# Reordering the start of a fused attention and expert kernel: first transposes, constants, weight loads and the second group's norms

### What is the reference?

```python
x = x + attn(layernorm(x))       # x: (8, 8192, 1024)
x = x + ffn(layernorm(x))

def attn(x):                     # 16 heads of 64, 256 features
    q, k, v = x @ Wq + bq, x @ Wk + bk, x @ Wv + bv      # by heads
    q_prime = exp(einsum('bnhd,df->bnhf', q, wq_feat))
    k_prime = exp(einsum('bnhd,df->bnhf', k, wk_feat))
    D_inv = 1.0 / (einsum('bnhf,bhf->bnh', q_prime, k_prime.sum(axis=1)) + 1e-06)
    context = einsum('bnhf,bnhd->bhfd', k_prime, v)
    out = einsum('bnhf,bhfd,bnh->bnhd', q_prime, context, D_inv)
    return out @ Wproj + bproj   # heads joined

def ffn(x):                      # one of 8 experts for each sequence
    e = argmax(x.mean(axis=1) @ Wr + br)
    return relu(x @ W1[e] + b1[e]) @ W2[e] + b2[e]
```

### What was edited?

The sync queue issues the transposes of x0 and x1 behind the loads of x0 and x1 and bk alone; the load of x2 and those behind it follow, and six constants move into slot 3. Wk, Wv and Wq are loaded as four quadrants each with a semaphore of their own; Wv and the features' weights wait until the first two transposes have landed. TensorE waits for the raw quadrants and the transposed x in parts 1 and 2 of slots 0 and 1, and for the combinations in part 6 (for x only in slot 0). VectorE combines Wk ahead of x, and the statistics and norms of x2 to x5 move into slots 0 to 2.

```diff
--- before.py
+++ after.py
@@ -178,9 +178,9 @@
     s_const = sem("s_const")
     s_bk = sem("s_bk")
     s_pconst = sem("s_pconst")
-    s_wk = sem("s_wk_loaded")
-    s_wv = sem("s_wv_loaded")
-    s_wq = sem("s_wq_loaded")
+    s_wk = [sem(f"s_wk_loaded{i}") for i in range(4)]
+    s_wv = [sem(f"s_wv_loaded{i}") for i in range(4)]
+    s_wq = [sem(f"s_wq_loaded{i}") for i in range(4)]
     s_wp = sem("s_wp_loaded")
     s_wc = sem("s_weights_combined")
     s_ms = sem("s_memset")
@@ -307,21 +307,14 @@
         ldxA(1)
         sp.dma_start(out=bkc[:], in_=bk_d.rearrange("(c p) -> p c", p=128),
                      allow_slow_non_contiguous=True).then_inc(s_bk, 16)
-        ldxA(2)
-        sp.dma_start(out=eyef[:], in_=eyef_d[:, :]).then_inc(s_const, 16)
-        sp.dma_start(out=iotap[:], in_=iota_d[:, :]).then_inc(s_const, 16)
-        sp.dma_start(out=rowc[0:1, :], in_=rowc_d[:, :]).then_inc(s_const, 16)
-        sp.dma_start(out=bqc[:], in_=bq_d.rearrange("(c p) -> p c", p=128),
-                     allow_slow_non_contiguous=True).then_inc(s_const, 16)
-        sp.dma_start(out=bvrep, in_=bvr_d[:, :]).then_inc(s_const, 16)
-        sp.dma_start(out=bprep, in_=bpr_d[:, :]).then_inc(s_const, 16)
         tpx(0)
         tpx(1)
+        ldxA(2)
         ldxA(3)
+        tpx(2)
         ldxA(4)
-        tpx(2)
+        tpx(3)
         ldxA(5)
-        tpx(3)
         xq_store(0)
         for T in range(2 * NG):
             g = T // 2
@@ -332,6 +325,14 @@
                 xq_store(g + 1)
             if 6 <= T + 6 < NH:
                 ldxA(T + 6)
+            if T == 3:
+                sp.dma_start(out=eyef[:], in_=eyef_d[:, :]).then_inc(s_const, 16)
+                sp.dma_start(out=iotap[:], in_=iota_d[:, :]).then_inc(s_const, 16)
+                sp.dma_start(out=rowc[0:1, :], in_=rowc_d[:, :]).then_inc(s_const, 16)
+                sp.dma_start(out=bqc[:], in_=bq_d.rearrange("(c p) -> p c", p=128),
+                             allow_slow_non_contiguous=True).then_inc(s_const, 16)
+                sp.dma_start(out=bvrep, in_=bvr_d[:, :]).then_inc(s_const, 16)
+                sp.dma_start(out=bprep, in_=bpr_d[:, :]).then_inc(s_const, 16)
 
         def ldxq(g):
             if g < 2:
@@ -517,14 +518,12 @@
                 if L == 1 and t == 0:
                     act.wait_ge(s_ldxA[1], 16)
                 apply(L, xA[L], t)
-        ln_rstd(2)
-        ln_rstd(3)
         for T in range(T_END + 1):
             for i in range(8):
-                if T == 0 and i == 2:
-                    ln_rstd(4)
-                if T == 1 and i == 2:
-                    ln_rstd(5)
+                if T < 2 and i == 3:
+                    ln_rstd(2 + 2 * T)
+                if T < 2 and i == 7:
+                    ln_rstd(3 + 2 * T)
                 if 37 <= T and T - 37 < NH:
                     L = NH + T - 37
                     if i == 0:
@@ -629,13 +628,17 @@
                     aggr(u, q // 2)
 
         def wcombine(W, s_in):
-            dve.wait_ge(s_in, 16)
+
+            dve.wait_ge(s_in[0], 16)
+            dve.wait_ge(s_in[1], 16)
             c3 = mark(dve.tensor_tensor(W["s3"], W["11"], W["21"], ALU.subtract))
             dve.wait_ge(s_d, c3)
+            dve.wait_ge(s_in[2], 16)
             c1 = mark(dve.tensor_tensor(W["21"], W["21"], W["22"], ALU.add))
             dve.wait_ge(s_d, c1)
             c2 = mark(dve.tensor_tensor(W["s2"], W["21"], W["11"], ALU.subtract))
             dve.wait_ge(s_d, c2)
+            dve.wait_ge(s_in[3], 16)
             dve.tensor_tensor(W["s4"], W["12"], W["s2"], ALU.subtract).then_inc(s_wc, 1)
 
         def xcombine(g, step):
@@ -774,28 +777,29 @@
         for b in range(2):
             dve.memset(V[b][:, :, :, 64:65], 1.0).then_inc(s_ms, 1)
         dve.memset(ones8[:, :], 1.0).then_inc(s_ms, 1)
-        statsA(2, range(4))
+        wcombine(WA, s_wk)
         for step in range(4):
             xcombine(0, step)
-        wcombine(WA, s_wk)
-        ln_nmr(2)
-        statsA(3, range(4))
-        ln_nmr(3)
         dve.wait_ge(s_bk, 16)
         for T in range(T_END + 1):
             kind = unit_kind(T)
             u_p = T - 36
             proj = 0 <= u_p < NH
             for i in range(8):
-                if T == 0 and i == 0:
-                    statsA(4, range(4))
-                if T == 0 and i == 3:
-                    ln_nmr(4)
+                if T == 0 and i == 2:
+                    statsA(2, range(4))
+                if T < 2 and i == 4:
+                    ln_nmr(2 + 2 * T)
+                if T < 2 and i == 5:
+                    statsA(3 + 2 * T, range(4))
+                if T in (1, 2) and i == 0:
+                    ln_nmr(1 + 2 * T)
                 if T == 1 and i == 0:
                     wcombine(WB, s_wv)
-                    statsA(5, range(4))
-                if T == 1 and i == 3:
-                    ln_nmr(5)
+                if T == 1 and i == 2:
+                    statsA(4, range(4))
+                if T == 2 * NG and i == 0:
+                    dve.wait_ge(s_const, 16 * N_CONST)
                 if T == 2 * NG and i == 1:
                     wcombine(WA, s_wq)
                 if 2 <= T < NH - 4:
@@ -1121,18 +1125,29 @@
             g = T // 2 if T < 2 * NG else (T - 2 * NG) // 2
             W = WB if kind == "v" else WA
             if n == 1:
-                if T < 2 * NG:
+                if T == 0:
+                    pe.wait_ge(s_tx[0], 16)
+                    pe.wait_ge(s_tx[1], 16)
+                elif T < 2 * NG:
                     pe.wait_ge(s_xc, 4 * (g + 1))
                 else:
                     pe.wait_ge(s_ldxq[g % 2], 16 * (g // 2 + 1))
-                if T in (0, 1, 2 * NG):
-                    pe.wait_ge(s_wc, {0: 1, 1: 2, 2 * NG: 3}[T])
+                if T in (0, 1):
+                    pe.wait_ge((s_wk if T == 0 else s_wv)[0], 16)
+                if T == 2 * NG:
+                    pe.wait_ge(s_wc, 3)
                 if T >= 1:
                     pe.wait_ge(s_c21[b], T)
             elif n == 2:
+                if T in (0, 1):
+                    pe.wait_ge((s_wk if T == 0 else s_wv)[3], 16)
                 if T >= 1:
                     pe.wait_ge(s_c12[b], T)
             elif n == 6:
+                if T == 0:
+                    pe.wait_ge(s_xc, 4)
+                if T in (0, 1):
+                    pe.wait_ge(s_wc, T + 1)
                 pe.wait_ge(s_sA[b], T + 1)
             elif n == 5:
                 pe.wait_ge(s_c11[b], T + 1)
@@ -1295,11 +1310,17 @@
                 group2(bX[q % 2], False, hs3[b], w2t3, s_q[7])
 
     def pool_prog(pool):
-        pool.dma_start(out=WA["raw"], in_=wk_d.rearrange("(dc p) c -> p dc c", p=128)
-                       ).then_inc(s_wk, 16)
+        QUAD = (("11", 0, 0), ("21", 0, 512), ("22", 512, 512), ("12", 512, 0))
+        for i, (q, r, cc) in enumerate(QUAD):
+            pool.dma_start(out=WA[q], in_=wk_d[r:r + 512, cc:cc + 512]
+                           .rearrange("(dc p) c -> p dc c", p=128)).then_inc(s_wk[i], 16)
+
+        for b in range(2):
+            pool.wait_ge(s_tx[b], 16)
+        for i, (q, r, cc) in enumerate(QUAD):
+            pool.dma_start(out=WB[q], in_=wv_d[r:r + 512, cc:cc + 512]
+                           .rearrange("(dc p) c -> p dc c", p=128)).then_inc(s_wv[i], 16)
         pool.dma_start(out=wkf[:], in_=wkf_d[:, :]).then_inc(s_pconst, 16)
-        pool.dma_start(out=WB["raw"], in_=wv_d.rearrange("(dc p) c -> p dc c", p=128)
-                       ).then_inc(s_wv, 16)
 
         def applyA(u):
             pool.wait_ge(s_nm, u + 1)
@@ -1317,8 +1338,9 @@
         for u in range(4, NH):
             applyA(u)
         pool.wait_ge(s_c[1][3], 2 * NG - 1)
-        pool.dma_start(out=WA["raw"], in_=wq_d.rearrange("(dc p) c -> p dc c", p=128)
-                       ).then_inc(s_wq, 16)
+        for i, (q, r, cc) in enumerate(QUAD):
+            pool.dma_start(out=WA[q], in_=wq_d[r:r + 512, cc:cc + 512]
+                           .rearrange("(dc p) c -> p dc c", p=128)).then_inc(s_wq[i], 16)
         pool.wait_ge(s_c[1][3], 2 * NG)
         pool.dma_start(out=WB["raw"], in_=wp_d.rearrange("(dc p) c -> p dc c", p=128)
                        ).then_inc(s_wp, 16)
```

### What does the profiler show before the change?

The page is one execution under the profiler, slowest core; times in us unless marked ns, Lnnn a source line. Parts: engine busy times, 40 slices in busy tenths (PEclk is TensorE's granted clock), DMA queues, the critical chain, the costliest instruction groups (busy, mean ns, idle before and its releaser), DMA issues.

```text
span 3073.0 us, 54223 instructions; the slowest of 8 cores (3032.2 to 3073.0 us)
## 1 busy us (share of the span) xinstructions
PE 2733.5 (89%) x17982; PEld 1520.4 (49%) x18310; DVE 1532.7 (50%) x3099; ACT 1141.6 (37%) x1542; POOL 548.7 (18%) x300
## 2 busy tenths in 40 slices
PE   1899999978888888873399999999969999999999
PEld 1566666656666666641144444444424444444444
DVE  3656565545565555553265544555644333333333
ACT  1566666655555555551144444444410000000000
POOL 1111111003444443442000000000121211112211
PEclk9999999999999999996699999999989999999999
DMA  9655555355767667659633444334774544555443
GB/s 185 166 131 131 131 134 143 104 108 151 199 186 197 182 182 195 171 160 129 117 100 101 117 114 114 102 105 110 152 177 165 178 165 164 177 185 177 173 165 123
DMA packets 346000, 458.49 MB, mean 149 GB/s; under 512 B 209772, under 2 KB 275708, under 8 KB 333444
## 3 DMA queue, kind: packets, MB, share of 16 engines
q1 hardware_dynamic: 327284, 395.47, 47.0%
q0 software_dynamic: 9232, 25.97, 5.2%
q10 hardware_dynamic: 9216, 33.56, 2.7%
HBM read 249.69 MB, written 180.36 MB: 140 GB/s over the span
## 4 chain that ended last, share of the span: by engine, by line
PE 77%; DVE 6%; issue 5%; ACT 5%; SPq 4%; DMA 2%; DVEq 0%; ACTq 0%; POOL 0%; POOLq 0%
PE pc L1257 21%; PE pc L1219 20%; PE pc L1158 9%; PE pc L1150 5%; PE pc L1176 5%; ACT arena L487 4%; PE pa L1257 3%; PE pa L1219 3%; PE pf L1046 3%; SPq L391 3%; PE pf L1088 3%; DMA hscr<-arena 2%; PE pa L1108 1%; PE pa L1067 1%; DVE bnst L609 1%
## 5 line engine op out<-in xcount | busy, mean ns | idle before, releaser
L1219 PE MATMUL pc<-arena 128*128 128x512 bf16 x3010 | 684.6, 381 | 94.3 <-DVE arena L893 50.8
L1257 PE MATMUL pc<-arena 128*128 128x512 bf16 x3010 | 668.3, 381 | 21.2 <-DVE arena L937 12.6
L487 ACT ACTIVATE arena<-pf 128x1024 bf16<-128x1024 f32 x512 | 523.7, 1023 | 362.3 <-PE pf L1088 197.6
L1219 PEld LDWEIGHTS pc<-arena 128*128 128x128 bf16 x3072 | 300.5, 98 | 457.3 <-issue 98.0
L1158 PE MATMUL pc<-arena 128*128 128x256 bf16 x3584 | 436.8, 274 | 65.9 <-DVE arena L639 65.0
L1257 PEld LDWEIGHTS pc<-arena 128*128 128x128 bf16 x3072 | 300.8, 98 | 383.8 <-issue 23.5
L1158 PEld LDWEIGHTS pc<-arena 128*128 128x128 bf16 x3584 | 351.8, 98 | 137.3 <-issue 69.4
L998 DVE SCALAR_TENSOR_TENSOR arena<-pc,arena 128x512 f32<-128x512 f32 x192 | 132.8, 691 | 433.4 <-PE pc L1257 420.3
L917 DVE SCALAR_TENSOR_TENSOR arena<-pc,arena 128x512 bf16<-128x512 f32 x256 | 176.8, 691 | 275.2 <-ACT arena L576 157.5
L1382 POOL TENSOR_TENSOR arena<-arena,ctxT 128x1024 f32<-128x1024 f32 x64 | 150.8, 2376 | 611.3 <-DMA arena<-x1scr 611.3
L1176 PE MATMUL pc<-arena 128*128 128x512 bf16 x934 | 231.0, 379 | 6.0 <-DMA arena<-arena 1.3
(11 more groups left out here) (110 smaller groups left out, 2577.3 us busy)
## 6 DMA issues: line engine op xcount, KB each, us to landing
arena<-x SPq DMA_DIRECT2D x64, 1024.0 KB, 7.3
hscr<-arena SPq DMA_DIRECT2D x128, 512.0 KB, 2.9
arena<-hscr SPq DMA_DIRECT2D x64, 1024.0 KB, 5.6
x1scr<-arena SPq DMA_DIRECT2D x32, 1024.0 KB, 4.3
arena<-x1scr SPq DMA_DIRECT2D x32, 1024.0 KB, 9.3
out<-arena ACTq DMA_DIRECT2D x64, 512.0 KB, 4.4
xqscr<-arena SPq DMA_DIRECT2D x16, 1792.0 KB, 8.8
arena<-xqscr SPq DMA_DIRECT2D x16, 1792.0 KB, 11.3
```

What stands on the lines that cost most here:

```text
L487: act.activation(qk[f % 4], PF[:, :], AF.Exp).then_inc(s_exp, 1)
L1219: i_m = pe.matmul(bank, wt[:, dc, :], mv[:, dc, :], start=(first and dc == 0), stop=(dc == 3), skip_group_check=True)
L1257: i_m = pe.matmul(bank, wt[:, i, :], mv[:, i, :], start=(first and i == 0), stop=(i == 15), skip_group_check=True)
```

### How fast was the old version?

| | before |
|---|---|
| median of 3 runs | 3075.02 us (3073.74 to 3080.13) |
| profiled execution, its own time | 3074.6 us |
| its span, slowest core | 3073.0 us (cores: 3032.2 to 3073.0 us) |
| TensorE matmul busy | 2733.5 us (89%) |
| VectorE, ScalarE, GpSimd busy | 50%, 37%, 18% |
| TensorE busy in 0 to 40 us, 40 to 70 us, 70 to 100 us | 0.00, 8.39, 22.98 us |

### Faster or slower?

The edit hardly moved the run time (-0.49%).

The changed kernel takes 3062.0 us (median of 20 runs) against 3079.22 us of the kernel before, run beside it; the ratio is 0.9951, with a 95% interval of 0.9936 to 0.9966. By the ratio the kernel is faster by some 15 us.

A forecast was written before the change was run, and what follows sets the result against it. No engine was at its limit; TensorE's wait for a serial chain bounded the start. Slot 0 23 us earlier, less Wv's and VectorE's waits, left slot 2 about 13 us earlier, kept to the end: 3062 us, between 3050 and 3072.

The forecast's parts named there:

- Serial start, shift to the end: At the start TensorE waits for a serial chain and everything behind runs in its order, so slot 2's start shifts the end.
- The size of the shift: Slot 0 starts near 38 us, 23 us earlier; slot 2 at 84 us instead of 97.42, a gain of about 13 us.
- the 16.4 us that the transposes took before: First transposes leave at about 21 us; the unchanged 16.4 us from issue to first combination lets slot 0 start near 38 us.
- 24.1 us from Wk: Wv, issued behind the transposes, lands near 65 us, as Wk needed 24.1 us; its combinations end near 70, slot 1 near 82.
- VectorE could hold slot 1 by a few us: Group 1's statistics, norms and transposes inside slots 0 and 1, and late x4 and x5, could hold slot 1 a few us more.
- The cause named for the shift: Transposes left the sync queue only at 35.53 us, behind the constants, of which one issue alone held it 16.20 us.
- Holding Wv was said to cost: Wv leaves only behind the transposes and lands near 65 us, so not all of slot 0's 23 us remains.
- Kept to the end: Slot 2's gain of about 13 us at the start stays whole to the kernel's end.
- The strongest way to the other side: Late x4 and x5 stall VectorE inside slot 1, Wv lands after 80 us, slot 2 begins at 100 or later: about 3079 us.

### Why was the prediction right in its number and wrong on the way?

The prediction was 3062 us, from 3050 to 3072 us, and faster. Measured: 3062.0 us, ratio 0.9951. But the start came earlier by twice as much as forecast, and part of that was lost later, which the prediction had excluded. The two errors cancelled: that the number is so close is luck.

**The main cause** is that the first products, and with them slot 2, start 25.8 us earlier (96.1 to 70.3 us, means of the cores), on a path on which everything behind runs in its order. When the changed kernel was delayed by a chain on VectorE, so that slot 2 fell back by 26.7 us, its slowest core ended 25.8 us later and the whole gain was gone (1.0049 of the kernel before).

**Serial start, shift to the end: right.** The prediction said that TensorE waits for a chain and that slot 2's start shifts the end. The delayed start shows it.

**The size of the shift: too small by half.** The prediction had slot 0 near 38 us and slot 2 at 84 us, a gain of 13 us. On the slowest core, from which it was worked out, they came at 30.04 and 72.08 us. The step that failed was to carry the 16.4 us that the transposes took before, from issue to first use, over to the new place: they took 11.2 us. In this kernel their time went with what was in flight beside them. Without the wait that holds the load of Wv back it was 23.1 us; with that wait alone added to a kernel in which it was 24.8 us, it was 12.4 us. The transposes also left at 18.68 us and not at 21 us, as x1 landed earlier, with x2's load behind it and Wk in quarters; the statistics of x1 started at 13.01 instead of 15.51 us. Of the terms behind slot 0, Wv's last quarter came 24.2 us after the issue of its first (30.32 to 54.51 us). The forecast took 24.1 us from Wk, but its 38 us and 24.1 us make 62 us, where it put 65 us. That VectorE could hold slot 1 by a few us was right: a sum behind the statistics of x5 held it 3.93 us.

**The cause named for the shift: only a part of it.** The prediction put the late transposes down to the constants on the sync queue. With the constants moved alone, slot 2 came 6.1 us earlier and the time was 1.0019 (0.9998 to 1.0040) of before: the transposes left 14.8 us earlier and then took 24.8 us instead of 16.4 us. With Wv held back too, slot 2 came 17.1 us earlier (ratio 0.9974, 0.9938 to 1.0009). The last 8.7 us are the quarters, the combination of Wk under the transposes, and the new order, which were not taken apart further. As steps towards slot 2: constants 6.1, Wv held 11.0, the rest 8.7 us. Undone singly in the changed kernel, the constants cost slot 2 4.7 us and the hold of Wv 12.2 us. Holding Wv was said to cost; it is the largest gain of the three.

**"Kept to the end": wrong.** Of 25.8 us, 18.4 us reach the mean of the cores' ends and 14.3 us the slowest core. The loss falls in three places.

- 1.6 us are gone by slot 36 (24.2 us left). The clock is at its lower level when slot 2 starts (0.67 granted from 72 to 78 us), and from the first product of slot 2 to that of slot 3 it takes 19.45 instead of 18.09 us (means of the cores), which is 1.4 of them.
- 4.2 us go in the slots from 36 to the router's product (20.0 us left): every second slot takes 21.87 instead of 21.52 us. This does not go with the time of the start. With 20 tiny operations and their waits put ahead of the start, slot 2 started 5.3 us later than in the changed kernel, the slots took 21.52 us and 4.3 us came back, while the changed kernel with the constants put back, whose slot 2 starts within 1 us of that, kept 21.87 us. It goes with what stands in the engines' programs: moving the constants alone, with one more wait of VectorE, was enough for 21.87 us. What in the engines makes 0.35 us of it stays open.
- The mean of the cores ends 18.4 us earlier and the slowest core 14.3 us. The stage that gathers the expert's weights spreads the cores (808 and 857 us on two cores that had come to the router's product within 1 us), and the slowest stands 24.4 us over the mean, where it stood 20.3 us over it before. In five further variants of the two kernels, each with 7 to 11 executions, it stood 26.0 to 30.2 us over the mean. The delayed kernel is one of them: started as late as the kernel before, it ended 5.1 us later by the mean of the cores and 11.5 us later by the slowest. Why the spread is larger was not settled; with so few executions, chance is not excluded for the changed kernel alone.

**The strongest way to the other side** was that late x4 and x5 and Wv push slot 2 to 100 us. The wait behind x5's statistics cost 3.93 us and Wv 5.55 us, and both fitted into the shift.

### What carries over to other kernels?

A wait for a queue and the transfer behind it are two terms, and moving the issue earlier can put the transfer among other traffic (with the constants moved alone, the transposes left 14.8 us earlier and took 8.4 us longer): read from the trace what is in flight at the new place, before a duration is carried over. At a cold start, hold back bulk loads that are needed late until the small transfers on the path have landed; here that was worth 11 to 12 us of slot 2, and freeing the queue of the constants 5 to 6 us. In a program where the slowest of several cores is measured, follow a shift by points on all cores (here slot 2, the router, the mean of the ends), or a gain and its losses can't be told from the spread.

### What did the runs show of the hardware that was not expected?

- The issue of one constant held the sync queue 16.20 us with x2 and Wv in flight and 7.59 us without; in the changed kernel issuing the two transposes held it 9.21 us, and 19.82 us when Wv was not held back.
- 20 small operations and their waits, put far ahead into the changed kernel's programs, changed the length of every second slot between 37 and 61 from 21.87 to 21.52 us. Eight kernels that differ in the start fall on one of these two values: 21.52 us in the kernel before and in the two with the added operations, 21.87 us in the rest, among them the kernel before with the constants moved and one wait added.
